# Split keys in DRAM as the 96 rows of the score product, one gather per part and half

## The diff under test

The store to DRAM writes each key term once for every pair it stands in, in three transfers of 3, 2 and 1 terms, so that `kscr` holds the 96 rows in order; the six pairs are put in another order for that. A gather is one transfer of 96 rows. The rows of ones are written by GpSimd instead of by transfers. Ahead of the queries two parts are loaded instead of three; the third is issued after the query rows, and the weights of later blocks are issued late in the loop.

```diff
--- before.py
+++ after.py
@@ -36,13 +36,15 @@
 LN_EPS = 1e-5
 MASKED = float(2.0 ** 100)
 LOWEST = -float(2.0 ** 101)
+TWO_ONES = 1.0 + 127.0 / 65536.0
 
 H0, D0 = 4, 64
 S0 = D0 ** -0.5
 H1, D1 = 16, 16
 S1 = D1 ** -0.5
-K_TERM = (0, 1, 0, 1, 2, 0)
-Q_TERM = (0, 0, 1, 1, 0, 2)
+K_TERM = (0, 1, 2, 0, 1, 0)
+Q_TERM = (0, 0, 0, 1, 1, 2)
+K_RUNS = ((0, 3), (3, 2), (5, 1))
 NJ = len(K_TERM)
 KROWS = NJ * D1
 KONES = KROWS + 3
@@ -240,7 +242,7 @@
         raw1 = v0[:, 1].rearrange("p t h d -> p (t h d)")[:, 0:3 * DC * D].rearrange("p (w c d) -> p w c d", w=3, c=DC)
 
 
-        kscr = [nc.dram_tensor(f"kscr{half}", (NCH, 3, P, DC, HW[half]), BF16).ap() for half in range(2)]
+        kscr = [nc.dram_tensor(f"kscr{half}", (NCH, NJ, P, DC, HW[half]), BF16).ap() for half in range(2)]
         vscr = nc.dram_tensor("vscr", (NCH, P, CT, VW), F32).ap()
 
         ctx_rows = a["ctx_1024"].rearrange("b m d -> (b m) d")
@@ -364,8 +366,8 @@
                     kh, f = kt3[half], kf[:, k % 2, 0:HW[half]]
                     pool.wait_ge(S("kvread0"), kv_done(f"J{k}", c))
                     if b == 0:
-                        if some(16 * c):
-                            pool.wait_ge(S(f"kscr{half}"), 16 * c)
+                        if some(48 * c):
+                            pool.wait_ge(S(f"kscr{half}"), 48 * c)
                     pool.tensor_copy(kh[:, 0, b], f).then_inc(S("k11"), 1)
                     pool.wait_ge(S("k11"), 4 * c + k + 1)
                     pool.tensor_tensor(kh[:, 1, b], f, kh[:, 0, b], ALU.subtract).then_inc(S("k21"), 1)
@@ -390,8 +392,9 @@
 
                 def store_keys(c, half):
                     sp.wait_ge(S("k31"), 4 * c + 2 * half + 2)
-                    sp.dma_start(kscr[half][c].rearrange("k p b m -> p k (b m)"),
-                                 kt3[half][:].rearrange("p k b m -> p k (b m)")).then_inc(S(f"kscr{half}"), 16)
+                    for j, n in K_RUNS:
+                        sp.dma_start(kscr[half][c, j:j + n].rearrange("k p b m -> p k (b m)"),
+                                     kt3[half][:, 0:n].rearrange("p k b m -> p k (b m)")).then_inc(S(f"kscr{half}"), 16)
 
                 def store_values(c):
                     sp.wait_ge(S("kvread0"), kv_done("V6", c))
@@ -407,7 +410,7 @@
                     if c < WEIGHT_PARTS:
                         load_later_weights(sp, c)
                 for half in range(2):
-                    sp.wait_ge(S(f"kscr{half}"), 16 * NCH)
+                    sp.wait_ge(S(f"kscr{half}"), 48 * NCH)
                     sp.wait_ge(S(f"vscr_{half}"), 16 * NCH // 2)
 
             @block.tensor
@@ -1292,10 +1295,9 @@
 
         def gather(sp, c, half):
 
-            for j in range(NJ):
-                sp.dma_start(krows[half][j * D1:(j + 1) * D1, c % R1].rearrange("d h m -> d (h m)"),
-                             kscr[half][c, K_TERM[j]].rearrange("(d h) b m -> d (h b m)", d=D1)
-                             ).then_inc(S(f"krows{half}_{c % R1}"), 16)
+            sp.dma_start(krows[half][0:KROWS, c % R1].rearrange("r h m -> r (h m)"),
+                         kscr[half][c].rearrange("j (d h) b m -> (j d) (h b m)", d=D1)
+                         ).then_inc(S(f"krows{half}_{c % R1}"), 16)
 
         def fetch_values(sp, c):
 
@@ -1303,14 +1305,7 @@
                          vscr[c].rearrange("p t w -> p (t w)")).then_inc(S(f"v1_{c % R1}"), 16)
 
         def l1_loads(sp):
-            gather(sp, 0, 0)
-            gather(sp, 0, 1)
-            for half in range(2):
-                sp.dma_start(krows[half][KROWS:KONES].rearrange("p s h (r c) -> p (s h r) c", c=P),
-                             onesb[KROWS:KONES].unsqueeze(1).to_broadcast([3, R1 * H1 * HT[half], P])
-                             ).then_inc(S("krows_ones"), 16)
-            fetch_values(sp, 0)
-            for c in range(1, R1):
+            for c in range(2):
                 gather(sp, c, 0)
                 gather(sp, c, 1)
                 fetch_values(sp, c)
@@ -1320,6 +1315,13 @@
             pool.memset(n31[:], 0.0).then_inc(S("n31_zero"), 1)
             pool.memset(acc1[:], 0.0).then_inc(S("acc1"), 1)
             pool.memset(run1[:], LOWEST).then_inc(S("run1_lowest"), 1)
+            pool.wait_ge(S("n31_zero"), 1)
+            pool.wait_ge(S("acc1"), 1)
+            pool.wait_ge(S("run1_lowest"), 1)
+            for half in range(2):
+                pool.memset(krows[half][KROWS:KONES].rearrange("p s h m -> p (s h m)").bitcast(F32),
+                            TWO_ONES).then_inc(S("krows_ones"), 1)
+                pool.wait_ge(S("krows_ones"), half + 1)
 
         renew(("ew0_in",))
         experts("moe0", a["L0_ffn_router_w"], True, a["L0_ffn_router_b"], a["L0_ffn_expert_b"], 1, False,
@@ -1375,6 +1377,15 @@
                         sp.dma_start(qrows[KROWS + k:KROWS + k + 1, c % 2],
                                      n3T1[k * HP:k * HP + H1, c % 2, :]).then_inc(S(f"mrow1_{c % 2}"), 16)
 
+                def late_weights(sp, part):
+
+                    if part == 0:
+                        o = (0, 6, 8, 10)
+                        for k, name in enumerate(("L1_attn_Wqkv", "L1_attn_Wout", "L1_attn_Wgate")):
+                            sp.dma_start(lraw[:, o[k]:o[k + 1]], wcols(a[name], o[k + 1] - o[k])).then_inc(S("lraw_in"), 16)
+                    elif part == 1:
+                        sp.dma_start(ew[:], a["L1_ffn_We"].rearrange("e (c p) d -> p (e c) d", p=P)).then_inc(S("moe1ew_in"), 16)
+
                 sp.wait_ge(S("q3"), 3)
                 sp.dma_start(qscr.rearrange("k (b p) q -> p (k b) q", b=DC),
                              q3[:].rearrange("p k b q -> p (k b) q")).then_inc(S("qscr"), 16)
@@ -1384,12 +1395,10 @@
                                  qscr[Q_TERM[j]].rearrange("(h d) q -> d h q", d=D1)).then_inc(S("qrows_in"), 16)
                 sp.wait_ge(S("qrows_in"), 16 * NJ)
                 sp.dma_start(qrows[0:KROWS, 1], qrows[0:KROWS, 0]).then_inc(S("qrows_copy"), 16)
+                gather(sp, 2, 0)
+                gather(sp, 2, 1)
                 rows(0)
-                sp.dma_start(ew[:], a["L1_ffn_We"].rearrange("e (c p) d -> p (e c) d", p=P)).then_inc(S("moe1ew_in"), 16)
-                for k, name in enumerate(("L1_attn_Wqkv", "L1_attn_Wout", "L1_attn_Wgate")):
-                    o = (0, 6, 8, 10)
-                    sp.dma_start(lraw[:, o[k]:o[k + 1]], wcols(a[name], o[k + 1] - o[k])).then_inc(S("lraw_in"), 16)
-
+                fetch_values(sp, 2)
                 for c in range(NCH):
                     if R1 <= c + 2 < NCH:
                         sp.wait_ge(S("st1"), UNITS * c)
@@ -1401,6 +1410,8 @@
                     if c + 3 < NCH:
                         sp.wait_ge(S("st1"), UNITS * c + HT[0] * 4)
                         gather(sp, c + 3, 0)
+                    else:
+                        late_weights(sp, c + 3 - NCH)
 
             @block.gpsimd
             def _(pool):
@@ -1425,7 +1436,7 @@
                     r, b = c % R1, sm_bank(("S", c, h))
                     if h == 0:
                         for half in range(2):
-                            pe.wait_ge(S(f"krows{half}_{r}"), 16 * NJ * (c // R1 + 1))
+                            pe.wait_ge(S(f"krows{half}_{r}"), 16 * (c // R1 + 1))
                     sm_free(("S", c, h))
                     for half in range(2):
                         ins = pe.matmul(bank[b + half][:, 0:HW[half]], qrows[0:KROWS, 0, h, :],
@@ -1460,8 +1471,6 @@
 
                     t, j, g = u // 4, u % 4, UNITS * c + u
                     if u == 0:
-                        if c == 0:
-                            pe.wait_ge(S("krows_ones"), 32)
                         if c == 1:
                             pe.wait_ge(S("qrows_copy"), 16)
                         pe.wait_ge(S(f"mrow1_{c % 2}"), 48 * (c // 2 + 1))
```

## The computation

```python
def _L1_xattn_ref(x_1, x_2, Wq, bq, Wk, bk, Wv, bv):
    ...
    q = (x_1 @ Wq.T + bq).reshape(Bt, Tt, N_HEADS, HEAD_DIM).transpose(0, 2, 1, 3)
    k = (x_2 @ Wk.T + bk).reshape(Bt, -1, N_HEADS, HEAD_DIM).transpose(0, 2, 1, 3)
    v = (x_2 @ Wv.T + bv).reshape(Bt, -1, N_HEADS, HEAD_DIM).transpose(0, 2, 1, 3)
    scores = jnp.einsum('bhqd,bhkd->bhqk', q, k) * HEAD_DIM ** (-0.5)
    attn = jax.nn.softmax(scores, axis=-1)
    out = jnp.einsum('bhqk,bhkd->bhqd', attn, v)
...
x = x + _L0_xattn_ref(_layernorm(x, axis=-1), ctx_1024, mask_BxSxS2_bf1, ...)
x = x + _L0_attn_ref(_layernorm(x, axis=-1), ...)
x = x + _L0_ffn_ref(_layernorm(x, axis=-1), ...)
x = x + _L1_xattn_ref(_layernorm(x, axis=-1), ctx_1024, ctx_1024, ...)
x = x + _L1_attn_ref(_layernorm(x, axis=-1), ...)
x = x + _L1_ffn_ref(_layernorm(x, axis=-1), ...)
```

## The kernel as it stood

| What | Value |
|---|---|
| time, median of 3 runs (lowest to highest) | 1309.77 us (1306.67 to 1312.68) |
| the profiled execution: its time, its span | 1300.77 us, 1299.1 us |
| busy: TensorE, VectorE, ScalarE, GpSimd | 83%, 43%, 42%, 21% of the span |
| granted TensorE clock: 0 to 640 us; 760 to 840 us; 860 to 1100 us | 0.98; 0.50; 0.89 to 0.92 |
| share of the DMA engines: 0 to 640 us; 760 to 812 us; 860 to 1100 us | 0.27; 0.89; 0.77 to 0.87 |
| TensorE waits for the query rows, up to 812.1 us | 42.7 us |
| gathers `krows<-kscr`, 84 each of | 256 KB and 192 KB |
| values `v<-vscr`, 14 of | 1004.5 KB |
| stores `kscr<-kt`, 14 each of 768 KB and 576 KB | 3.5 us from issue to landing |

### Profiler output for the unedited kernel

The page is one execution under the profiler, slowest core; times in us unless marked ns, Lnnn a source line. Parts: engine busy times, 40 slices in busy tenths (PEclk is TensorE's granted clock), DMA queues, the critical chain, the costliest instruction groups (busy, mean ns, idle before and its releaser), DMA issues. The chain is left out here.

```text
span 1299.1 us, 22645 instructions
## 1 busy us (share of the span) xinstructions
PE 1074.4 (83%) x8596; PEld 618.1 (48%) x8596; DVE 557.8 (43%) x1151; ACT 540.1 (42%) x1219; POOL 272.3 (21%) x325
## 2 busy tenths in 40 slices
PE   7999999999999999977398500887877778888966
PEld 4455455554455554544398300254444444555644
DVE  2222232232332232329963200875655655666524
ACT  2444444544444543437123200154444445545751
POOL 2434333343333343335341000000000000000000
PEclk9999999999999999989698755599889888888996
DMA  4432342322423312110000798367888778777000
GB/s 125 155 113 99 123 143 93 107 81 75 147 82 106 106 56 74 74 51 1 1 1 1 89 137 154 109 82 114 125 127 120 119 120 128 141 118 119 3 2 5
DMA packets 56740, 117.80 MB, mean 91 GB/s; under 512 B 14942, under 2 KB 43894, under 8 KB 53974
## 3 DMA queue, kind: packets, MB, share of 16 engines
q1 hardware_dynamic: 56662, 116.72, 41.2%
HBM read 81.88 MB, written 34.00 MB: 89 GB/s over the span
## 5 line engine op out<-in xcount | busy, mean ns | idle before, releaser
L1539 DVE TENSOR_REDUCE mx<-bank 128x1 f32<-128x896 f32 x224 | 239.7, 1088 | 181.4 <-PE bank L1431 180.3
L1612 ACT ACTIVATE p<-bank 128x512 f32<-128x512 f32 x392 | 213.1, 595 | 198.0 <-PE bank L1474 197.3
L481 PE MATMUL bank<-Wv,ctxT 128*128 128x512 f32 x392 | 181.5, 603 | 0.0
L1431 PE MATMUL bank<-krows,qrows 96*128 96x512 bf16 x448 | 138.2, 400 | 51.6 <-DMA qrows<-qscr 42.7
L1487 PE MATMUL bank<-p,v 128*32 128x128 f32 x3136 | 138.9, 293 | 40.1 <-issue 34.8
L1474 PE MATMUL bank<-qrows,krows 99*128 99x128 bf16 x1568 | 132.2, 231 | 22.4 <-issue 22.4
L1487 PEld LDWEIGHTS bank<-p,v 128*32 128x32 f32 x3136 | 79.7, 114 | 116.6 <-issue 73.8
L1474 PEld LDWEIGHTS bank<-qrows,krows 99*128 99x128 bf16 x1568 | 96.0, 103 | 66.2 <-issue 62.0
L554 DVE CUSTOM_DVE_ANT_0 sc<-bank,pen 128x448 f32<-128x448 f32 x112 | 65.8, 621 | 118.2 <-issue 118.2
L481 PEld LDWEIGHTS bank<-Wv,ctxT 128*128 128x128 f32 x392 | 70.1, 190 | 81.9 <-issue 81.0
L1658 POOL MEMSET blk<- 128x128 f32 x1 | 0.2, 204 | 483.5 <-POOLq L1368 483.5
(11 more groups left out here) (285 smaller groups left out, 1340.7 us busy)
## 6 DMA issues: line engine op xcount, KB each, us to landing
krows<-kscr SPq DMA_DIRECT2D x84, 256.0 KB, 9.6
krows<-kscr SPq DMA_DIRECT2D x84, 192.0 KB, 17.0
vscr<-v1s SPq DMA_DIRECT2D x14, 1004.5 KB, 4.0
v<-vscr SPq DMA_DIRECT2D x14, 1004.5 KB, 20.8
ctx<-ctx SPq DMA_DIRECT2D x14, 896.0 KB, 6.2
kscr<-kt SPq DMA_DIRECT2D x14, 768.0 KB, 3.5
kscr<-kt SPq DMA_DIRECT2D x14, 576.0 KB, 3.5
ew<-L_ffn_expert_w SPq DMA_DIRECT2D x1, 2048.0 KB, 10.7
```

Of the source, the lines that this page charges most:

```text
L481: ins = pe.matmul(bank[kv_bank(op, s)][:], ctxT0[:, i, k * P:(k + 1) * P], Wv01[:, i].rearrange("p w o -> p (w o)"), start=(i == 0), stop= ...
L1431: ins = pe.matmul(bank[b + half][:, 0:HW[half]], qrows[0:KROWS, 0, h, :], krows[half][0:KROWS, r, krow(h), :], start=True, stop=True)
L1539: dve.tensor_reduce(mx1[:, c % 2, h:h + 1], psum[:, b:b + 2, :].rearrange("p b n -> p (b n)")[:, 0:CH], AX.X, ALU.max).then_inc(S("smread1 ...
L1612: act.activation(p1[:, g % PR, :], bank[ST1[g % 3]][:], ACT.Exp).then_inc(S("exp1"), 1)
```

## On the chip

The edit saved 10.4% of the run time.

| | before | after |
|---|---|---|
| time, median (lowest to highest) | 1308.78 us (1306.67 to 1312.68) | 1172.95 us (1171.34 to 1175.49) |
| ratio after / before, 95% interval | | 0.8961 (0.8931 to 0.8991) |
| span of the profiled execution | 1299.1 us | 1173.7 us |

A forecast was written before the change was run, and what follows sets the result against it. The prediction took transfers, not TensorE, to bound the loop, and queued loads to delay the queries. It summed 1310 - 46 - 76 + 5 = 1193 us and predicted 1195 us, range 1172 to 1262.

The forecast's parts named there:

- The loop: Loop over the parts: bound by transfers at 120 GB/s, eleven parts fall from 31.4 to 24.5 us, 76 us saved.
- The forecast's other case: Gathers: 96 rows go no faster than 16, the loop keeps 31 us a part, only 30 to 40 us saved, about 1272.
- Ahead of the queries: Before the second cross-attention's scores: an earlier barrier and a queue emptied sooner save 46 us in all.
- The first term: Barrier behind the expert block: falls from 764.04 to about 738 us, as the queue issues fewer loads, 26 us saved.
- The second term: Queue before the queries: 7.6 MB at an estimated 200 GB/s, empty near 757 us, scores some 20 us earlier still.
- The doubled stores: First stage: doubled stores should hide there, DMA engines being busy a quarter of the time; 5 us allowed.
- the forecast's way to a slower kernel: First stage: doubled stores on its path, 14 parts at 7 us more, 98 us, 1382 us; chance of slower 0.02.

## Review

### Why the prediction was right

**The main cause.** The kernel became 136 us faster mainly because a gather no longer moves 16 neighbouring rows at a time: one transfer now spreads its rows over 96 partitions. With everything else of the change kept and only the gathers put back to six transfers of 16 neighbouring rows, the kernel took 1270.4 us instead of 1173; with the same six transfers, each taking every sixth row, 1174.3 us. The rate while gathers run was 118 to 130 GB/s in the first and 215 to 250 GB/s in the second. So neither the smaller number of transfers nor the new layout in DRAM as such made the loop faster; the layout matters because it lets one transfer hold rows of all six terms. Whether it is the partitions written together or the rows of DRAM read together that count is not shown: both changed at once.

The Trainium skill, page "SBUF — State Buffer", section "Door 1: The DMA port swizzle", says that DMA bandwidth depends on how many of 16 SBUF ports the partitions reach, with four neighbouring partitions to a port; by its formula 16 aligned neighbours reach four ports and rows 0, 6, ..., 90 reach 13. The page's 435 GB/s over 16 ports would give an estimate of 109 GB/s for four ports and 353 for 13. The runs, with 118 to 130 GB/s against 215 to 250, agree with the direction and nearly with the first figure, not with the second. The ports themselves are not seen in any trace here.

**The loop, forecast at 76 us saved.** The argument was that transfers at 120 GB/s and not TensorE bound it, and that a part would fall from 31.4 us to the 24.5 us of the first part, whose keys were there already. It fell to 24.1 us, and the stretch by 80 us in the traces. The size held, and so did the argument in the main: slow gathers made the part long. How they did so is more than the forecast had. TensorE lost 56.9 us in 11 waits, not for keys but, as the trace is read here, for its own instructions: 1.2 to 1.9 us before the end of each wait a 16 KB packet of the instruction queue had come in. The keys came next, from 1.2 us before to 2.5 us after TensorE asked for them, so on this reading they would have held the loop soon after; how much each alone would have cost is open. In the kernel after, no such wait is longer than 1.0 us and the keys come 2.4 to 5.1 us early. Behind a wait the clock was at its lower level; the granted clock rose from 0.89 to 1.00 on the mean. The number came out because the first part ran free of both, so its 24.5 us were TensorE's own pace.

The forecast's other case, that 96 rows go no faster than 16 and the kernel takes about 1272 us, has its counterpart in the run with gathers of 16 neighbouring rows, 1270.4 us.

**Ahead of the queries, forecast at 46 us in all.** The traces give 51 us from the start of the expert block to the first score, but not as it was split up. The first term was the barrier: behind the expert block the engines would no longer wait until the queue has issued its last load. It was sized too large: 26 us were expected, 18.5 came. Two VectorE operations of 0.23 us in the expert block took 7.37 and 7.80 us, because GpSimd was filling the rows of ones. With the fills put behind the making of the queries both were at 0.23 us and the block with its barrier took 18.4 us instead of 27.6, close to what had been expected. That cost mostly hid behind another: that kernel's time, 1169.5 us, is not to be told from 1173, since the query store then came back only after 7.4 us, behind the two parts still on the queue. The second term was the transfers that stand before the queries on the queue, and it was sized too small: 20 us were expected from a rate of 200 GB/s, an estimate; 32.6 came. In the change as made the queue was already empty, and the query store came back after 2.3 us instead of 34.9. In the run with the fills later, where the queue's end shows, 7.6 MB had passed by the return of the query store, 32.5 us after the first gather, at least 230 GB/s. That the sum of the two came within 5 us is partly luck: one was too large by 7.5 us, the other too small by 12.6.

**The doubled stores, allowed at 5 us.** The expert block starts 3.3 us later, and 0.2 to 1.9 us later in the other runs with the new layout. The stores hide almost wholly; the forecast's way to a slower kernel, 98 us of stores on the path, did not occur.

**The sum.** 1195 us against 1173. About 9 us of the 22 are the base: the terms were read from a trace that was that much shorter than the 1310 us from which they were taken off. Another 2.5 us are that the trace of the kernel after is longer than its median, and 2 us that the sum gave 1193 and the forecast said 1195. The rest is the start and the loop, 5 and 4 us more than forecast, with the stores 2 us cheaper and the last blocks 2 us dearer, for which no cause was sought.

How much each piece is worth depends on the other: the reordered start with 16-row gathers brought 34 us (1304.8 to 1270.4), and 26 us on top of the spread gathers (1199.1 to 1173); the spread gathers with the old start brought 106 us (1304.8 to 1199.1), and 97 with the new (1270.4 to 1173).

### What to carry to other kernels

Where transfers bound a loop far below the rate that others reach in the same trace, look at which rows each one takes together: here six transfers of 16 rows went at half the rate when the rows were neighbours, and taking every sixth row instead brought back all of it. When an engine stands idle and no releaser is shown, look for packets of the instruction queue at the end of the wait before you put it down to data: the price of busy DMA engines can be instructions that come late. Keep what a later stage needs at once (here 192 KB of queries) ahead of what may come late on the same queue, and look at what the issuing itself holds up at the next barrier. A fill moved to an idle engine is not free if another engine's operations wait for it (here 9 us of the expert block with its barrier).

### What the runs showed of the hardware that had not been expected

- TensorE waited for its own instructions while other transfers kept the DMA engines busy. Each of the 11 waits of 3.4 to 7.1 us in the loop before ended 1.2 to 1.9 us behind a 16 KB packet of the instruction queue; those packets took 1.6 to 1.9 us, where in the loop after none took over 1.4 us. With the gathers put back to 16 neighbouring rows there were 11 such waits again, 61.3 us; with every sixth row none over 1.4 us.
- A GpSimd fill of three partitions blocked some VectorE operations here for its whole length. The two fills took 18.17 us for 12,288 and 9,216 float32 a partition; a TENSOR_SCALAR of 128x8 that came during each took until its end (7.37 and 7.80 us instead of 0.23), while a TENSOR_TENSOR and a TENSOR_REDUCE just before, during the first fill, took 0.17 and 0.16 us, and in the run with the fills later the reductions from PSUM beside their end were not slowed. The Trainium skill, page "SBUF — State Buffer", section "SBUF: two separate sides", tells of a port pair that GpSimd and some VectorE operations hold exclusively; the trace agrees in that one waits for the whole of the other.
- A wait of 5.6 us of TensorE in the loop was followed by matmuls at the lower clock (0.50 granted where it had been 1.00): the next 16 value products took 1.08 us, not 0.64. A part fell by 7.3 us where its waits had been 5.2 us.
- Two transfers that write small pieces (the rows of ones, 252 KB in all, in packets of 256 bytes) held the issuing queue 19.7 us before the change and 14.7 us when they were put back beside the spread gathers.
